# Reordering the first edge stage and the set-up of a four-layer graph network

### Which function is being tuned?

```python
m = norm(node[src]) @ W_src + norm(node[dst]) @ W_dst   # equivariant layer norm of both gathered rows
w = rbf @ W_rbf                                # radial weights, 16 -> 352 per edge
m1_s, m1_v = _cg_tp(m_s, m_v, y0, y1, w...)    # products with the edge's directions
a = leaky(m1_s @ W_alpha) . alpha_dot          # one logit per head
alpha = segment_softmax(a, dst)
val = gated(m1 @ W_val); m2 = _cg_tp(val, y, w2); h = m2 @ W_vlin
agg = segment_sum(alpha * h, dst)              # 50,000 rows
x = layernorm(x + node + agg @ W_p)            # node stage
```

### Which lines change?

Four things. In E0's lists: `norm_stats` moves from behind `inputs` (before `products`) to between `first_outputs` and `inputs`, one trip further ahead; the three matmuls of the next trip's radial weights are placed singly, before the first half of the outputs, before the second half, and behind the transposes of the normalised rows, in TensorE's list and in ScalarE's; the ring has 12 steps and three banks. In GpSimd's list the gathers run three trips ahead and the powers two; in trips 0 to 2 the powers stand ahead of the scatters, later behind. In the set-up the weights are loaded half by SyncE and half by ScalarE's queue, and the indices of the first trips are loaded ahead of them. `agg` is cleared from ScalarE's queue by 17 transfers, from the six node buffers `AG` instead of a tile `zeros`, after all the weights and the first two trips' gathers.

```diff
-RING_E = {0: 10, 1: 6, 2: 6, 3: 9}
+RING_E = {0: 12, 1: 6, 2: 6, 3: 9}
...
 # sync
+                    sp.wait_ge(w_zero, 1 + N_CLEAR)
+                    for dst, src in loads[0::2]:
+                        sp.dma_start(dst, src, allow_slow_non_contiguous=True).then_inc(w_load, 16)
...
-                    for i in range(24):
-                        sp.dma_start(az[i], zeros[:, :, :].broadcast_to((128, 4, 784))).then_inc(z_store, 16)
...
 # gpsimd
                 def edge_trip(tr):
-                    if l == 0 and tr.has(1, ETRIPS):
-                        inv_norms(tr.shift(1))
-                    if tr.has(ahead, ETRIPS):
-                        gathers(tr.shift(ahead))
+                    late = l == 0 and tr.g is not None and tr.g < 3
+                    if tr.has(3, ETRIPS):
+                        gathers(tr.shift(3))
+                    if late:
+                        inv_norms(tr.shift(2))
                     if tr.has(-1, ETRIPS):
                         scatters(tr.shift(-1))
+                    if l == 0 and not late and tr.has(2, ETRIPS):
+                        inv_norms(tr.shift(2))
...
 # scalar
+            for dst, src in loads[1::2]:
+                ac.dma_start(dst, src, allow_slow_non_contiguous=True).then_inc(w_load, 16)
+            ac.wait_ge(w_zero, N_CLEAR + 2)
+            ac.wait_ge(w_load, N_LOAD)
+            for b in range(2):
+                ac.wait_ge(S2["gath"][b], 32 * T)
+            az = agg.rearrange("(p i) f -> p (i f)", p=128)
+            for i in range(Z_DMAS):
+                lo, hi = i * Z_PER * AW, min((i + 1) * Z_PER, Z_ROWS) * AW
+                ac.dma_start(az[:, lo:hi], AGall[:, 0:hi - lo]).then_inc(z_store, 16)
...
                     for h in range(2):
+                        if tr.has(1, ETRIPS):
+                            radial_chunk(tr.shift(1), h)
                         ac.wait_ge(S["ob_full"], ob_val(ph, tr, f"o{h}"))
...
 # tensor
                 def outputs(tr):
-                    pe.wait_ge(S["prod_done"], cnt(ph, "prod_done", tr, nc_))
...
                             if l == 0:
+                                if tr.has(1, ETRIPS):
+                                    radial_chunk(tr.shift(1), j // 2)
+                                if j == 0 and tr.has(1, ETRIPS):
+                                    pe.wait_ge(S["prod_done"], cnt(ph, "prod_done", tr, nc_))
                                 ob_free(ob_val(ph, tr, f"o{j // 2}"))
...
                     outputs(tr)
                     if tr.has(1, ETRIPS):
-                        norm_and_messages(tr.shift(1))
-                        radial_out(tr.shift(1))
+                        norm_t(tr.shift(1))
+                        radial_chunk(tr.shift(1), 2)
+                        messages_in(tr.shift(1))
                     pe.wait_ge(S["e2_done"], cnt(ph, "e2_done", tr))
                     inputs_t(tr, E2, "t")
...
 # vector
                     def edge_trip(tr):
-                        if tr.has(1, ETRIPS):
-                            norm_stats(tr.shift(1))
                         products(tr)
                         if tr.has(1, ETRIPS):
                             norm_rows(tr.shift(1))
                         if tr.has(-1, ETRIPS):
                             attention(tr.shift(-1))
                         first_outputs(tr)
+                        if tr.has(2, ETRIPS):
+                            norm_stats(tr.shift(2))
                         if tr.has(1, ETRIPS):
                             inputs(tr.shift(1))
```

More of the change, by code:

```diff
@@ L244, in ring_step @@
     if l == 0:
-        lead = 7
+        lead = 8
         if what[0] == "t":
-            return 0, lead + (0 if tr.g == ETRIPS - 1 else 7) + k
+            return 0, lead + (1 if tr.g == ETRIPS - 1 else 9) + k
         if tr.g == 0:
-            return None, {"n": 0, "e": 3, "w": 4}[what[0]] + k
-        return -1, lead + {"e": 0, "n": 1, "w": 4}[what[0]] + k
+            return None, {"n": 0, "e": 4, "w": 5}[what[0]] + k
+        return -1, lead + {"e": 1, "w0": 2, "w1": 3, "n0": 4, "n1": 5, "n2": 6, "w2": 7}[what]
     eh = 3 if l == 3 else 2
@@ L284, in ring_inc @@
 def ring_inc(l, what):
-    return 2 if l == 3 and what == "h" else 1
+    return 2 if (l, what) in ((3, "h"), (0, "e"), (0, "t0")) else 1
 def ob_val(ph, tr, what):
@@ L338, in gnn_kernel @@
         ones_k = sb("ones_k", [EP, EP])
-        zeros = sb("zeros", [128, 1, 784])
         dst_i = sb("dst_i", [EP, ET], i32)
@@ L439, in gnn_kernel @@
         X = [sb(f"X{q}", [NP, T, XW]) for q in range(NBUF)]
-        AG = [sb(f"AG{q}", [NP, T, AW]) for q in range(NBUF)]
+        AGall = sb("AG", [NP, NBUF * T * AW])
+        AG = [AGall[:, q * T * AW:(q + 1) * T * AW].rearrange("p (t f) -> p t f", t=T) for q in range(NBUF)]
         XA = [sb(f"XA{q}", [NP, T]) for q in range(NBUF)]
@@ L602, in gnn_kernel @@
         N_CLEAR = len(cleared)
+        Z_ROWS, Z_PER = AROWS // 128, NBUF * T
+        Z_DMAS = -(-Z_ROWS // Z_PER)
         N_LOAD = 16 * len(loads)
@@ L619, in _ @@
             sp.dma_start(dst_i[:, :], A["dst"].rearrange("(p t) -> p t", t=ET)).then_inc(g_load, 16)
-            sp.dma_start(hrow_i[:, :], A["dst"].rearrange("(a p t) -> t a p", a=1, t=ET)[0]
-                         .broadcast_to((EP, EP)), allow_slow_non_contiguous=True).then_inc(g_load, 16)
             dcol = A["dst"].rearrange("(p t) -> p t", t=ET)
@@ L630, in _ @@
                          allow_slow_non_contiguous=True).then_inc(g_load, 16)
[L632 to L639, removed]
             for l in range(4):
@@ L662, in load_radial, with load_y, load_runs, load_attrs @@
                     sp.dma_start(es_in[tr.b][:, 0:T * rad], es_v[tr.lin(1, 0)]).then_inc(S2["ldr"][tr.b], 16)
-                def load_attrs(tr):
+                def load_y(tr):
                     q = tr.q
                     sp.dma_start(y_in[q][:, :, :], y_v[tr.lin(1, 0)]).then_inc(S4["ldy"][q], 16)
+                def load_runs(tr):
+                    q = tr.q
                     sp.dma_start(kc[q][:, :, :], k_v[tr.lin(1, 0)]).then_inc(S4["ldy"][q], 16)
+                def load_attrs(tr):
+                    load_y(tr)
+                    load_runs(tr)
                 for g in range(2):
@@ L671, in _ @@
                     load_radial(Trip(0, g))
-                    load_attrs(Trip(0, g))
+                    load_y(Trip(0, g))
                 if l == 0:
-                    sp.wait_ge(w_load, N_LOAD)
-                    az = agg.rearrange("(p i) f -> p (i f)", p=128).rearrange("p (i k f) -> i p k f", k=4, f=784)
-                    for i in range(24):
-                        sp.dma_start(az[i], zeros[:, :, :].broadcast_to((128, 4, 784))).then_inc(z_store, 16)
+                    sp.wait_ge(w_zero, 1 + N_CLEAR)
+                    for dst, src in loads[0::2]:
+                        sp.dma_start(dst, src, allow_slow_non_contiguous=True).then_inc(w_load, 16)
+                    sp.wait_ge(w_dve, GRAPH_STEPS)
+                    sp.dma_start(runs_d[:, :, :], runs[:, :, :]).then_inc(g_store, 16)
+                    sp.dma_start(scix_d[:, :], scix[:, :]).then_inc(g_store, 16)
+                    sp.wait_ge(g_store, 32)
+                for g in range(2):
+                    load_runs(Trip(0, g))
                 next_idx(Trip(0, 2))
@@ L768, in _ @@
                 gp.memset(t[:, :], 0.0).then_inc(w_zero, 1)
-            gp.memset(zeros[:, :, :], 0.0).then_inc(w_zero, 1)
+            gp.memset(AGall[:, :], 0.0).then_inc(w_zero, 1)
             gp.memset(ident[:, :], 0.0).then_inc(w_zero, 1)
@@ L815, in scatters @@
                     if tr.g == 0 and l == 0:
-                        gp.wait_ge(z_store, 16 * 24)
+                        gp.wait_ge(z_store, 16 * Z_DMAS)
                         gp.sem_inc(go, 1)
@@ L833, in inv_norms @@
                     c.end()
-                ahead = 3 if l else 2
-                for g in range(ahead):
-                    gathers(Trip(0, g))
+                gathers(Trip(0, 0))
+                gathers(Trip(0, 1))
                 if l == 0:
                     inv_norms(Trip(0, 0))
+                gathers(Trip(0, 2))
+                if l == 0:
+                    inv_norms(Trip(0, 1))
                 def edge_trip(tr):
-                    if l == 0 and tr.has(1, ETRIPS):
-                        inv_norms(tr.shift(1))
-                    if tr.has(ahead, ETRIPS):
-                        gathers(tr.shift(ahead))
+                    late = l == 0 and tr.g is not None and tr.g < 3
[3 more added lines that the diff above has]
+                        inv_norms(tr.shift(2))
                     if tr.has(-1, ETRIPS):
                         scatters(tr.shift(-1))
+                    if l == 0 and not late and tr.has(2, ETRIPS):
+                        inv_norms(tr.shift(2))
                 trips(gp, ETRIPS, edge_trip, EBUF, 3)
@@ L932, in _ @@
         def _(ac):
```

(65 more changed lines are left out.)

### What does the profiler show before the change?

How to read it: one execution, slowest core, us unless ns; L and a number is a source line. 1 busy time by engine, 2 the same in 40 slices (tenths; PEclk the granted TensorE clock), 3 DMA queues, 4 the chain that set the end, 5 groups by cost and what they waited for, 6 DMA issues and landing times.

```text
span 5526.8 us, 96494 instructions
## 1 busy us (share of the span) xinstructions
PE 4073.6 (74%) x19471; PEld 3025.4 (55%) x19471; DVE 3974.2 (72%) x14143; ACT 2295.1 (42%) x4753; POOL 3492.9 (63%) x4409
## 2 busy tenths in 40 slices
PE   1588888888866668777666667877666699997887
PEld 1466666666645554454455545544466455555665
DVE  2588888888869994444588865545688766665998
ACT  0233333333325553333244443333355544443777
POOL 2477777777734447888644458888556678785444
PEclk9787787778778787888766668888776699998999
DMA  5411111111118872222356542222477522223776
GB/s 172 154 35 35 37 35 35 35 36 36 35 40 227 235 217 56 53 53 53 87 178 182 174 131 53 55 54 55 144 210 213 167 58 62 61 62 101 235 235 206
DMA packets 760876, 594.36 MB, mean 108 GB/s; under 512 B 307759, under 2 KB 643135, under 8 KB 760720
## 3 DMA queue, kind: packets, MB, share of 16 engines
q1 hardware_dynamic: 603152, 449.29, 28.2%
q0 software_dynamic: 157568, 143.55, 11.0%
HBM read 361.87 MB, written 245.17 MB: 110 GB/s over the span
## 4 chain that ended last, share of the span: by engine, by line
DVE 34%; PE 20%; issue 17%; POOL 13%; DMA 7%; ACT 4%; SPq 3%; DVEq 1%; POOLq 1%; ACTq 0%
POOL agg L820 6%; PE ps L1143 5%; DVE nbs L1876 5%; PE ps L1227 3%; DVE AGN L1823 3%; DMA agg<-OUT,scid 3%; PE ps L1253 3%; DVE R L1852 3%; PE ps L1315 2%; POOL G L790 2%; DVE nmv L1883 2%; DMA es_in<-in_edge_attr 2%; DVE R L1864 2%; PE ps L1257 2%; SPq L678 2%
## 5 line engine op out<-in xcount | busy, mean ns | idle before, releaser
L820 POOL DMA_INDIRECT agg<-OUT,scid x800 | 1039.6, 1300 | 322.9 <-issue 254.2
L1533 DVE TENSOR_TENSOR PR<-ps,WT 128x500 f32<-128x500 f32 (+1 forms) x500 | 329.7, 676 | 709.3 <-PE ps L1315 688.9
L1372 PE MATMUL ps<-nwm,WT 128*128 128x128 f32 (+1 forms) x3136 | 590.8, 346 | 186.2 <-DVE R L1852 185.5
L1372 PEld LDWEIGHTS ps<-nwm,WT 128*128 128x128 f32 x3136 | 524.4, 243 | 277.9 <-DVE R L1852 233.0
L1253 PE MATMUL ps<-rb,PR 128*125 128x193 f32 (+2 forms) x1600 | 543.2, 427 | 96.4 <-ACT O L1014 43.0
L790 POOL DMA_INDIRECT G<-tab_a,gidx x400 | 519.6, 1299 | 135.8 <-issue 125.8
L790 POOL DMA_INDIRECT Y<-in_x,gidx x300 | 415.5, 1385 | 208.4 <-issue 208.4
L874 POOL TENSOR_TENSOR nrs<-nrs,mhalf 128x4 f32<-128x4 f32 x392 | 411.5, 1050 | 71.9 <-POOL nrs L873 71.9
L1143 PE MATMUL ps<-ident,es_in 125*16 125x125 f32 (+2 forms) x800 | 153.5, 328 | 346.5 <-DMA es_in<-in_edge_attr 341.8
L1876 DVE BATCH_NORM_STATS2 nbs<-R 128x6 f32<-128x160 f32 x1568 | 394.0, 314 | 13.5
L950 ACT ACTIVATE WT<-ps 128x500 f32<-128x500 f32 (+1 forms) x500 | 293.3, 587 | 251.8 <-PE ps L1227 251.8
(11 more groups left out here) (255 smaller groups left out, 10100.2 us busy)
## 6 DMA issues: line engine op xcount, KB each, us to landing
X<-tab_a SPq DMA_DIRECT2D x196, 322.0 KB, 3.7
agg<-zeros SPq DMA_DIRECT2D x24, 1568.0 KB, 19.1
AG<-agg SPq DMA_DIRECT2D x98, 384.0 KB, 3.1
tab_a<-Y SPq DMA_DIRECT2D x100, 322.0 KB, 4.3
AG<-agg SPq DMA_DIRECT2D x98, 328.0 KB, 4.5
AG<-agg SPq DMA_DIRECT2D x98, 324.0 KB, 3.8
AG<-agg SPq DMA_DIRECT2D x98, 322.0 KB, 3.5
X<-tab_b SPq DMA_DIRECT2D x98, 322.0 KB, 4.2
```

The costliest lines, as they stand in the source:

```text
L820: gp.indirect_dma_start(agg[:, :], bass.IndirectOffsetOnAxis(ap=scid[b][:, j:j + 1], axis=0), OUT[b][:, j, :], None, bounds_check=AROWS - ...
L1372: pe.matmul(NPO[b][:, j // 2, o + 32:o + w], NT[b][:, j * NP:(j + 1) * NP], nwm[l][:, :], start=l < 3, stop=True, skip_group_check=l == 3)
```

### How long did it take before?

| what | value |
|---|---|
| span of the profiled execution | 5526.8 us (its own time 5528.55 us) |
| busy share of the span: TensorE, VectorE, ScalarE, GpSimd | 74%, 72%, 42%, 63% |
| 600 to 900 us, inside E0: busy TensorE, VectorE, GpSimd | 252.01, 257.60, 216.27 us |
| granted TensorE clock there | 0.79 |
| trips between 600 and 1200 us | 21 (28.6 us each) |
| VectorE's `norm_rows` waiting for GpSimd's power there | 33.0 us in 21 waits |
| first use of the weights by TensorE | at 69.10 us |
| 160 to 200 us: busy TensorE, VectorE | 6.04, 0.51 us |

### What was predicted before the run?

It took the loop in which VectorE and TensorE take turns to bound each trip of the first edge stage. Trips +106 us and set-up 65 us less gave net +41 us: 5575 us, range 5480 to 5670.

### Faster or slower?

Change in run time: +1.1%.

The changed kernel takes 5598.39 us (median of four runs, 5593.15 to 5602.20); the kernel before, run beside it, takes 5534.99 us (5534.29 to 5542.61). The ratio is 1.0106, 95% interval 1.0092 to 1.0120: slower by some 63 us. The profiled execution of the changed kernel took 5593.15 us, with a span of 5591.3 us.

What follows compares the result with a forecast made beforehand.

Steps and rivals of the forecast that it cites:

- the loop: First edge stage, VectorE and TensorE taking turns: 27.8 us per trip before; 2.9 us of statistics move in, 30.8 taken.
- the trips' term: First edge stage: each trip 2.2 us longer over some 48 trips, +106 us.
- The wait for the power: First edge stage: removing this wait, 1.6 us a trip, gains nothing since it lies in VectorE's slack while TensorE works.
- The radial chunks: Two chunks moved ahead of output halves fill TensorE's gaps, adding up to 1.0 us each, or little at high clock.
- The set-up: Start of the kernel: gets shorter, estimated at 65 us less.
- The failing step: Set-up estimate: weights' issue halved, gathers starting before it ends, clear earlier and not holding back powers; 65 us less together.
- The rival: First edge stage: TensorE keeps full clock, trip stays near 28.6 us, about 5470 us; faster by over 0.2%: 0.29.

### Why was the prediction right?

The kernel was forecast slower, 5575 us within 5480 to 5670, and measured 5598.39 us against 5534.99 before.

- **The main cause is the place of the statistics.** Putting the statistics (`norm_stats`) alone back behind `inputs` brought the changed kernel from 5598.4 to 5498.9 us, 99.5 us of its time and 2.0 us of each trip. In the first edge stage VectorE and TensorE hand each other work once round per trip: inputs (VectorE), transposes and outputs (TensorE), first_outputs (VectorE), the next inputs. Statistics ahead of `products` run while TensorE transposes; between first_outputs and inputs they delay the hand-over. In one traced trip the messages that `inputs` takes had been copied out at 835.9 us, before first_outputs ended at 837.16, so the statistics filled no wait; and TensorE, once its 2.9 us of transposes there were done, stood 3.8 us until the inputs came. The prediction read this from the loop, 27.8 us without them and 30.8 with them; measured were 28.86 and 30.99 us per trip.
- **That the trips' term came out so close is in part luck.** Its 2.2 us are a summed loop of 30.8 less a measured trip of 28.6; from loop to loop the step is 3.0 us, 144 us over 48 trips, where 100 were measured. The prediction gave no reason why the time by which the trip exceeded its loop before should vanish.
- **The wait for the power was priced at nothing, and no run tests that alone.** It was 33.0 us in 21 trips and vanished, and the trip grew by 2.1 us, so its end could not make up for the statistics. But in the trip traced before the change the chain of waits runs through GpSimd's power (807.08 us), so the wait was not slack everywhere, and the 1 us between trip and loop may have been its worth. With the statistics put back 23.6 us of it returned, and the trip was 29.0 us.
- **The radial chunks** (the three matmuls of the next trip's radial weights, two of which moved ahead of the output halves) **were rightly put at the low end** of 0 to 2 us a trip. With them alone put back the kernel took 5581.3 us: 17 us less, 0.3 us a trip. Each now takes 1.03 us in the chain, at a granted TensorE clock of 1.00 (the level of 2.4 GHz), where three in a row took 5.29 us at 0.50 (1.2 GHz); and it stands in a gap that measured 0.87 and 0.71 us without it.
- **The set-up was mis-sized: 65 us expected, 36 measured.** The failing step named earlier weights, earlier gathers and an earlier clear as gains, gave one figure for all, and put nothing against it for the issue of the clear, which held ScalarE. TensorE could use the weights at 50.67 us instead of 69.10, but the inputs of the first two trips did not come earlier. In the timelines, before and after the change (first and last start):

```profile
L1504 DVE TENSOR_REDUCE EE<-tmp x2: 584/584/585, 121.1 to 148.6; 125x128 f32<-125x384 f32 x2
```

```profile
L1555 DVE TENSOR_REDUCE EE<-tmp x2: 584/586/587, 125.4 to 159.2; 125x128 f32<-125x384 f32 x2
```

  ScalarE stood in the issue of the clear until 97.9 us, and in the changed kernel the chain of waits goes from there through the first two trips to the third:

```profile
93.15 4.75 ACTq L954
...
123.04 5.34 PE ps L1265 x6
...
159.84 3.59 PE ps L1176 x16
...
191.35 3.60 PE ps L1176 x16
```

  So the whole gain lies between the second trip's inputs and the third's, 31.5 us instead of 78.2; 10.6 us of it go to the second trip's coming later. Before, the indices for the third trip were loaded in SyncE's list behind the issue of the clear, and GpSimd stood until they came; now it goes on 36.9 us earlier:

```profile
185.15 1.34 POOL L790 DMA_INDIRECT Y<-in_x,gidx  x1 [55.06 <-issue]
```

```profile
148.30 1.34 POOL L793 DMA_INDIRECT Y<-in_x,gidx  x1 [18.85 <-issue]
```

  That moment is a second limit, close behind the first: GpSimd gathers for the fourth trip there, and the third trip's powers stand behind these gathers in its list. Issuing the clear from SyncE's queue freed ScalarE 47 us sooner and moved the first trip's inputs from 125.4 to 78.4 us, yet GpSimd went on at 148.44, the third trip's inputs came at 187.4 us, and the kernel took 5595.9 us. The moment follows the end of the clear's transfers. The busy time of the engines in two stretches (the two columns at the end are the transfer engines' share and GB/s), first before, then after the change:

```profile
145.00:178.00 33.00, 9.21 (x30) 5.35 (x28) 4.15 (x12) 3.63 (x7) 0.00 (x0) 0.55 1.03 402
178.00:200.00 22.00, 6.04 (x28) 5.56 (x28) 0.51 (x4) 0.51 (x2) 9.85 (x8) 0.66 0.37 98
```

```profile
100.00:145.00 45.00, 30.14 (x102) 21.04 (x102) 19.70 (x78) 11.16 (x21) 17.13 (x12) 0.89 0.99 402
145.00:178.00 33.00, 24.80 (x125) 19.31 (x123) 26.11 (x86) 11.42 (x21) 21.65 (x16) 0.79 0.27 56
```

  The transfer engines are full at about 400 GB/s until some 180 us before and 145 us after, 35 us earlier, and GpSimd goes on 3 to 5 us after that in both; that the index loads wait for the engines fits this, but no run isolates it. Of the 35 us the earlier start of the clear gives 27.0 (50.60 us for 77.60); where the rest comes from is open, since the transfers are also larger (2304 KB for 1568). The Trainium skill, "DMA: Bandwidth & Descriptors", section "Queues, rings and completion order", says that the queues of SyncE and ScalarE run on the same 16 transfer engines. The runs agree as far as they go: whichever queue issued the clear, the engines were full at 0.99 from 100 to 145 us, and the index loads from SyncE's queue let GpSimd go on at 148.30 and 148.44. With statistics and chunks put back and the set-up kept, the third trip's inputs came 41.9 us earlier, so about 6 of the missing 29 us may be put down to the longer first trips.
- **The rival did not come true, though the clock rose.** The way to the other side was a TensorE that keeps its full clock and so shortens the loop. The granted clock rose from 0.79 to 0.81 between 600 and 900 us (with the chunks alone put back it was 0.73, so their place does hold it up), and TensorE's busy time fell from 252.0 to 220.0 us, with trips of 30.99 us for 28.86, so 22.7 us a trip for 24.2. But the transposes at the head of the loop, which now start after 3.80 us without work, took 3.59 us for 3.60, at a granted clock of 0.50 (1.2 GHz) both times, and VectorE's two old parts of the loop took 9.0 and 4.0 us for 9.1 and 3.9. With the statistics alone put back and the clock at 0.81 the trip was 29.00 us, no shorter than the 28.86 before the change.

So +106 us were foreseen and +100 measured for the trips, and -65 and -36 for the start; the 29 us missing at the start, less the 6 that the trips gave back, are the 23 us by which 5575 fell short of 5598.

### What carries over to other kernels?

When two engines hand work back and forth once per trip, read the loop from the chain of waits and ask of each step that is moved whether it lands on the loop or in the other engine's shadow; a wait that disappears is worth something only if it lay on the loop. A longer wait is no loss by itself either: TensorE's wait for `E` stayed when the time was won back. Several early starts in a set-up do not add: find the transfer or the engine whose end releases the first steady trip, count by how much that end moves, and look for the limit next behind it.

### What did the runs show of the hardware?

The same 500-column radial matmul took 911 ns per piece in the kernel before and 630 ns in the changed one (128 output rows, 600 to 1200 us). It goes with its place in TensorE's list: 630 ns too with the statistics put back, and 1076 and 919 ns in the two runs with the chunks put back. Before, it followed the messages, in a stretch that begins after waits for ScalarE's copies; now two of three stand right behind dense matmuls. In the lists of groups, before and after:

```profile
L1227 PE MATMUL ps<-esT,fc 16*128 16x500 f32 x80 | 61.6, 911 | 0.0
```

```profile
L1265 PE MATMUL ps<-esT,fc 16*128 16x500 f32 x80 | 44.0, 630 | 0.0
```

The Trainium skill, "TensorE: Matmul & The Clock Gate", section "Part 1: The HAM clock gate", gives the clock two levels, 1.2 and 2.4 GHz. The traces agree: a pair of pieces took 1.03 us behind dense matmuls, at a granted clock of 1.00 (820.85 to 821.88 us of the changed kernel), and 5.29/3 = 1.76 us behind the messages, at 0.50 (854.60 to 859.90 us of the kernel before). Ahead of the first, TensorE had worked 8.3 us without a break; ahead of the second, it had been busy for 5.68 of 7.6 us.

The 17 transfers of the clear, 16 of them of 2304 KB, held ScalarE's list for 47.31 us while it issued them: about 1.3 us each up to 63.0 us, then 4.5 to 9.1 us each. With the clear on SyncE, ScalarE's first work, a table load ahead of its first copy, began at 50.99 us; behind the clear it began at 97.99.
